# Cross attention and a mixture of experts on one core: two pairs per output projection, routing later, and two neighbouring tokens in each partition

## The chip, the cores and the metric

The kernel runs on 1 core of one Trainium2 chip. The metric is the device time of one execution in microseconds. Three runs of the kernel before gave 918.57, 921.76 and 923.59 us, a median of 921.76.

## The reference

There are 128 sequences of 64 tokens, each token a row of 128 numbers, and as many rows of context. Everything is fp32.

```python
x = x + xattn(layernorm(x), ctx, ctx, Wq, Wk, Wv, Wo, bo, mask)   # 16 heads of 64, causal, masked softmax
x = x + ffn(layernorm(x), ...)                                    # 8 experts, the best 2 for each token

def ffn(x):
    z = layernorm(x) * g + b
    probs = softmax(z @ rW + rb); top-2 of 8, weights normalized to sum 1
    hid = gelu(z @ W1[e] + b1[e]); out_e = hid @ W2[e] + b2[e]
    return x + sum over the two chosen experts of weight * out_e
```

## The kernel before

A *pair* is two sequences, 128 tokens: one token in each partition. There are 64 pairs, in 16 groups of four; `xs` keeps all tokens in SBUF from the first load to the last store, one pair in one slice `xs[:, n, :]`. Loads of x and context and the stores of the output go group by group, 256 KB each, through the queue of SyncE (`load_next`, `store`); one packet is one token's row, 512 bytes.

The attention of one pair n = 4g + i goes like this on TensorE (`group`, from L1066): every second pair an input unit `P` (transposes of the normalized rows and of the context, for two pairs at a time); the first half of the values `V0`; the scores; the projection of the pair before last (`project`, L1004); then key units `K0` to `K3` (they make queries and keys of the pairs after next) with the transposes `T0`, `T1` of the last pair's probabilities between them; the second half of the values `V1`; and the last pair's attention product (`attend`, L992). Values and keys are split products: three float32r matmuls, high by high, low by high and high by low (L899, L900, L903). Scores, attention product and projection are plain fp32 products, and each of those is two passes, a weight load and a matmul each.

Units go through a ring of five PSUM banks in the order of `ORDER` (made by `pair_units`, L45). A unit waits until the unit five places earlier has been copied out of its bank (`ring_free`). ScalarE does most of these copies, in a fixed order of its own (`group`, L780): input copy, first half of the exponential, `V0`, `K0`, second half of the exponential, `T0`, `K1`, `T1`, the mask seeds of the next scores with `K2` and `K3` between them, `V1`, and the two copies `O0`, `O1` of the attention product into `oT`. VectorE (`group`, L1449) makes the low part of the inputs (L1251), subtracts the row maximum from the scores (`shift_half`), adds the projected rows to `xs` (`add_attention`) and normalizes the probabilities (`normalize_half`). Every engine takes its instructions strictly in the order of the code, and a wait holds all behind it. The third matmul of `V1` waits for the copies of `T1` and for the banks of `O0` and `O1` (`heads_free`, L986).

`project` takes the transposed heads `oT` of one pair as the stationary operand, eight blocks of 128 x 128, and streams `wo_s` past them, 128 columns each: 8 products, 16 passes a pair. The result has tokens in partitions.

The routing of the group before runs along in pairs 1 to 3: statistics (VectorE, pair 1), normalizing (GpSimd), four transposes `RZ` (TensorE, in the middle of pair 2) and their copy (ScalarE), router product `RL` (end of pair 2), the top-2 choice `route_a` (VectorE, at the start of pair 3, before the scores are shifted), the counting product `RX` (TensorE, middle of pair 3), and slot numbers `route_c` (VectorE, before the normalizing). GpSimd then scatters rows to the experts' lists in HBM, one indirect DMA of 128 rows at a time, over the following group.

After the last group a tail finishes pairs 62 and 63. Then the expert stage goes over 71 tiles of 256 tokens (load, transposes, up, gelu, down, scatter back), and the last part adds the results to `xs` and stores it.

Of the kernel before, what the change touches and what calls it, by code (L numbers as in the profile page):

```python
# [104 lines left out]
def xattn_ffn_kernel(nc, x, ctx_in, mask, Wq, Wk, Wv, Wo, bo, ln_g, ln_b, rW, rb, W1, b1, W2, b2, out):  # L107
# [24 lines left out]
    x_t = x.rearrange("(n two) s d -> (two s) n d", two=2)  # L132
    c_t = ctx_in.rearrange("(n two) s d -> (two s) n d", two=2)
    out_t = out.rearrange("(n two) s d -> (two s) n d", two=2)
# [3 lines left out]
    with ExitStack() as es:  # L138
# [19 lines left out]
        oT = sb("oT", [P, H // 2, P])  # L158
# [125 lines left out]
        o_ps = bank[7]  # L284
        vec_at, rb_at, b1_at = (bank[7][:, at:at + n] for at, n in ((0, E * FC + 2), (32, E), (64, E * FC)))
# [22 lines left out]
        att_ps = sem("att_ps")  # L308
        att_ok = sem("att_ok")
# [37 lines left out]

        def aligned_loop(engine, first, end):

            return nc.Fori(first, end, engines=[engine], head_slot={engine: 0})  # L350
# [4 lines left out]
        assert DONE <= ADD_FROM and len(ADD_AT) == FG and NT == 71  # L355

# [28 lines left out]
        def _(sp):  # L385
            sp.dma_start(xs[:, 0:GP, :], x_t[:, 0:GP, :]).then_inc(ld_x, 16)
            sp.dma_start(wq_s, Wq.rearrange("d (a n) -> d a n", a=2)).then_inc(ld_w[0], 16)
            sp.dma_start(wk_s, Wk.rearrange("d (a n) -> d a n", a=2)).then_inc(ld_w[1], 16)
            sp.dma_start(c_in[:, :, :], c_t[:, 0:GP, :]).then_inc(ld_c, 16)
# [6 lines left out]
            sp.dma_start(xs[:, GP:2 * GP, :], x_t[:, GP:2 * GP, :]).then_inc(ld_x, 16)  # L396
# [14 lines left out]
            def load_next(gr, g, last=False):  # L411

                sp.wait_ge(unit, gr.done("P0"))
                sp.dma_start(c_in[:, :, :], c_t[:, bass.ds(g * GP + GP, GP), :]).then_inc(ld_c, 16)
                if not last:
                    sp.wait_ge(st_ok, 9 * g + 18)
                    sp.dma_start(xs[:, bass.ds(g * GP + 2 * GP, GP), :],
                                 x_t[:, bass.ds(g * GP + 2 * GP, GP), :]).then_inc(ld_x, 16)
# [43 lines left out]
            def store(g):  # L462
                sp.wait_ge(fin, FIN * g + FIN)
                sp.dma_start(out_t[:, g * GP:g * GP + GP, :], xs[:, g * GP:g * GP + GP, :]).then_inc(stored, 16)
# [242 lines left out]
        def _(act):  # L707
# [6 lines left out]
            def input_unit(gr, name, par):  # L714
# [3 lines left out]
                act.activation(in_h[par][:, :, :], ps.rearrange("p (w t) -> p w t", w=2), ACT.Copy).then_inc(act_ev, 1)  # L718
# [44 lines left out]
            def heads_unit(gr, name):  # L763
# [3 lines left out]
                act.activation(oT[:, :, S * b:S * b + S], ring[gr.bank(name)].rearrange("p (j q) -> p j q", q=S),  # L767
                               ACT.Copy).then_inc(act_ev, 1)

# [10 lines left out]
            def group(g, first=False, last=False):  # L780
                gr, r = group_of(g, first, last), g - 1
                for i in range(GP):
# [16 lines left out]
                    if i == 2 and not first:  # L799
                        r_unit(gr)  # L800
# [11 lines left out]
                    if not (first and i == 0):  # L812
                        for b in range(2):
                            heads_unit(gr, f"O{i}{b}")
                    if i == 3 and not first:
# [80 lines left out]
        def _(pe):  # L896
# [107 lines left out]
            def project(n, taken):  # L1004

                pe.wait_ge(act_ev, taken)
                if isinstance(n, int) and n == 0:
# [3 lines left out]
                else:  # L1011
# [54 lines left out]
            def group(g, first=False, last=False):  # L1066
                gr, r = group_of(g, first, last), g - 1
                kept = start if first else group_of(0, True) if isinstance(g, int) and g == 1 else group_of(g - 1)
                for i in range(GP):
# [10 lines left out]
                    if not (first and i < 2):  # L1080
                        project(n - 2, gr.done(f"O{i - 1}1", 0) if i else kept.done("O31", 0))
# [10 lines left out]
                    if i == 2 and not first:  # L1092
                        r_transposes(gr, r)
# [11 lines left out]
                    if i == 2 and not first:  # L1105
                        r_logits(gr)
# [15 lines left out]
            project(NP - 2, group_of(NG - 1, last=True).done("O31", 0))  # L1122
# [4 lines left out]
            project(NP - 1, tail.done("O01", 0))  # L1127
# [61 lines left out]
        def _(dve):  # L1189
# [58 lines left out]
            def input_unit(gr, name, par):  # L1248

                dve.wait_ge(act_ev, gr.done(name, 0))  # L1250
                dve.tensor_tensor(in_l[par][:, :, :], ring[gr.bank(name)].rearrange("p (w t) -> p w t", w=2),  # L1251
                                  in_h[par][:, :, :].bitcast(F32), ALU.subtract).then_inc(dve_ev, 1)

            def add_attention(n):
                dve.wait_ge(att_ps, n + 1)
                dve.tensor_tensor(xs[:, n, :], o_ps[:, 0:D], xs[:, n, :], ALU.add).then_inc(att_ok, 1)
# [192 lines left out]
            def group(g, first=False, last=False, tables=None):  # L1449
# [3 lines left out]
                for i in range(GP):  # L1453
# [8 lines left out]
                    if i == 3 and tables is not None:  # L1462
                        tables()
# [12 lines left out]
                    if not (first and i < 2):  # L1476
                        if i == 2:
                            dve.wait_ge(bo_ok, g + 1)
                        add_attention(n - 2)
# [4 lines left out]
                    if i == 3 and not first:  # L1484
                        dve.wait_ge(unit, gr.done("RX"))
# [209 lines left out]
```

## Time and profile before

| | us |
|---|---|
| runs | 918.57, 921.76, 923.59 (median 921.76) |
| profiled execution, its own time | 920.67 |
| its span | 918.9 |
| one group of four pairs (431.04 to 472.22) | 19.50 + 21.68 |
| mean granted TensorE clock | 0.971 |

| engine | busy us | share of the span |
|---|---|---|
| TensorE matmul | 847.0 | 92% |
| TensorE weight load | 745.8 | 81% |
| VectorE | 738.5 | 80% |
| ScalarE | 608.7 | 66% |
| GpSimd | 509.6 | 55% |

Times are microseconds from the span's start. In the rows PE is TensorE's matmul, PEld its weight load, DVE VectorE, ACT ScalarE, POOL GpSimd, and SP SyncE; L1014 is line 1014 of the kernel. The end of a matmul is modelled and matmuls overlap, so the spacing of their starts is read and not their length. A row of several instructions (x16) gives the first one's start and the time to the last one's end.

### The profile page before, as it was taken

What the parts mean: (1) busy time and instruction counts of PE and PEld (TensorE: products, weight loads), DVE (VectorE), ACT (ScalarE), POOL (GpSimd) and SP (SyncE); (2) the same over time, 40 slices, a digit from 0 to 9 for tenths busy, and PEclk for the clock granted to TensorE, in tenths of its full rate; (3) what the DMA queues carried; (4) which work ended last, traced back from release to release, by engine and by line L of the source; (5) the groups of instructions that cost most, each with busy time, mean ns of one, the idle gap of its engine ahead of it and who ended that gap; (6) DMA issues with size and microseconds to landing.
All of it is one profiled execution on the core that took longest, in us unless ns stands there. A gap on an engine that the chain in (4) does not pass through costs nothing. (4 is left out here: it accounts for less than half of the span.)

```text
span 918.9 us, 35804 instructions
## 1 busy us (share of the span) xinstructions
PE 847.0 (92%) x13368; PEld 745.8 (81%) x13368; DVE 738.5 (80%) x2238; ACT 608.7 (66%) x1317; POOL 509.6 (55%) x608
## 2 busy tenths in 40 slices
PE   8999899999999999999999999999979878888970
PEld 6989798888988898888888898898867667777750
DVE  5877689898988989898988899998758786556774
ACT  5676677776777677766777677766736545455763
POOL 3732546374645536374644536463536777777771
PEclk9999999999999999999999999999989999998895
DMA  9200101011010101011010101000103253335866
GB/s 286 60 26 2 43 9 41 9 40 32 17 34 12 40 6 40 9 40 34 15 37 9 40 6 40 11 29 13 37 25 95 85 138 97 100 94 178 226 195 217
DMA packets 55671, 56.72 MB, mean 62 GB/s; under 512 B 7336, under 2 KB 48594, under 8 KB 55602
## 3 DMA queue, kind: packets, MB, share of 16 engines
q1 hardware_dynamic: 46651, 37.94, 14.7%
q0 software_dynamic: 8640, 17.84, 5.7%
q8 instruction: 35, 0.57, 0.3%
q14 instruction: 35, 0.28, 0.1%
q10 hardware_dynamic: 310, 0.08, 0.0%
HBM read 32.62 MB, written 23.23 MB: 61 GB/s over the span
## 5 line engine op out<-in xcount | busy, mean ns | idle before, releaser
L899 PE MATMUL bank<-in_h,Ah 128*128 128x256 f32 x654 | 208.7, 319 | 16.3 <-DVE Al L1562 15.7
L772 ACT ACTIVATE pr<-pr 128x512 f32<-128x512 f32 x128 | 80.8, 631 | 183.5 <-DVE pr L1265 183.5
L701 POOL DMA_INDIRECT mixed<-kf,ix_i x142 | 143.8, 1013 | 52.9 <-issue 38.1
L725 ACT ACTIVATE kf<-bank 128x512 f32<-128x512 f32 x256 | 157.2, 615 | 1.8 <-PE bank L903 0.9
L903 PE MATMUL bank<-in_h,Al 128*128 128x256 f32 x512 | 144.8, 283 | 0.0
L899 PEld LDWEIGHTS bank<-in_h,Ah 128*128 128x128 f32 x654 | 125.7, 192 | 23.3 <-DVE Al L1562 20.0
L900 PE MATMUL bank<-in_l,Ah 128*128 128x256 f32 x512 | 144.6, 282 | 0.0
L605 POOL DMA_INDIRECT slots<-zrow,slot_ix x120 | 122.5, 1021 | 36.7 <-issue 23.3
L1014 PE MATMUL bank<-wo_s,oT 128*128 128x128 f32 x1024 | 133.2, 284 | 2.4 <-ACT oT L767 2.4
L540 POOL TENSOR_TENSOR idle_p<-half 128x1 f32<-128x1 f32 x121 | 41.1, 342 | 167.3 <-DVE slot_ix L1356 144.6
L1275 DVE TENSOR_TENSOR pr<-pr,ri 128x512 f32<-128x512 f32 x128 | 126.2, 986 | 4.4
L1014 PEld LDWEIGHTS bank<-wo_s,oT 128*128 128x128 f32 x1024 | 120.9, 194 | 6.9 <-ACT oT L767 2.7
L1263 DVE TENSOR_REDUCE mx<-bank 128x8 f32<-128x512 f32 x128 | 87.5, 683 | 26.2 <-PE bank L1030 26.1
L545 POOL TENSOR_TENSOR rs<-ve,half 128x4 f32<-128x4 f32 (+1 forms) x32 | 43.5, 1360 | 101.9 <-DVE ve L1204 76.8
L900 PEld LDWEIGHTS bank<-in_l,Ah 128*128 128x128 f32 x512 | 98.1, 192 | 0.0
L903 PEld LDWEIGHTS bank<-in_h,Al 128*128 128x128 f32 x512 | 97.3, 190 | 0.0
L1157 PE MATMUL bank<-kf,pr 128*128 128x128 f32 x568 | 86.0, 297 | 12.0 <-ACT pr L850 12.0
L1265 DVE TENSOR_TENSOR pr<-bank,mx 128x512 f32<-128x512 f32 x128 | 88.5, 692 | 4.4
L1157 PEld LDWEIGHTS bank<-kf,pr 128*128 128x128 f32 x568 | 72.1, 199 | 23.1 <-ACT pr L850 17.5
L1030 PEld LDWEIGHTS bank<-kf 64*64 64x64 f32 x4096 | 67.5, 137 | 23.9 <-issue 23.9
L1271 DVE TENSOR_REDUCE sm<-pr 128x8 f32<-128x512 f32 x128 | 86.6, 676 | 0.0
L999 PEld LDWEIGHTS bank<-pT,vf 64*64 64x64 f32 x4096 | 66.3, 136 | 19.7 <-issue 18.7
(190 smaller groups left out, 1921.4 us busy)
## 6 DMA issues: line engine op xcount, KB each, us to landing
kf<-slots SPq DMA_DIRECT2D x71, 130.0 KB, 2.1
kf<-mixed SPq DMA_DIRECT2D x12, 512.0 KB, 5.2
xs<-in_x_dram SPq DMA_DIRECT2D x16, 256.0 KB, 3.3
c_in<-in_ctx_dram SPq DMA_DIRECT2D x16, 256.0 KB, 3.0
out_dram<-xs SPq DMA_DIRECT2D x16, 256.0 KB
mixed<-kf,ix_i POOLq DMA_INDIRECT x142
vf<-mixed SPq DMA_DIRECT2D x4, 512.0 KB, 4.4
slots<-zrow,slot_ix POOLq DMA_INDIRECT x120
```

What stands on the lines that cost most here:

```text
L605: pool.indirect_dma_start(out=slots, out_offset=bass.IndirectOffsetOnAxis(ap=ix[:, k, t:t + 1], axis=0), in_=rows[:, t, :], in_offset=None ...
L701: pool.indirect_dma_start(out=mixed, out_offset=bass.IndirectOffsetOnAxis(ap=ix_i[buf][:, j:j + 1], axis=0), in_=y_sb[buf][:, j, :], in_of ...
L725: act.activation(kfs[par][:, 2 * u:2 * u + 2, :], ring[gr.bank(name)].rearrange("p (h t) -> p h t", h=2), ACT.Copy).then_inc(act_ev, 1)
L899: pe.matmul(ps, lh, rh, start=True, stop=False)
L900: pe.matmul(ps, lh, rl, start=False, stop=False)
L903: return pe.matmul(ps, ll, rh, start=False, stop=True)
L1014: last = pe.matmul(o_ps[:, 0:D], oT[:, j, :], wo_s[:, j, :], start=(j == 0), stop=(j == H // 2 - 1))
L1157: last = pe.matmul(into[:, j, :], hid[deep][:, c, j * P:(j + 1) * P], w_f[deep][:, c * D:(c + 1) * D], start=False, stop=(c == FC - 1), sk ...
L1263: dve.reduce_max(mx[:, par, hs], src, AX_X).then_inc(sm_st, 1)
L1265: dve.tensor_tensor(by_seq(par, t), src, mx[:, par, hs].unsqueeze(2).to_broadcast([P, 8, S]), ALU.subtract).then_inc(shifted, 1)
L1271: dve.reduce_sum(sm[:, par, hs], by_seq(par, t), AX_X).then_inc(sm_st, 1)
L1275: dve.tensor_tensor(by_seq(par, t), by_seq(par, t), ri[:, par, hs].unsqueeze(2).to_broadcast([P, 8, S]), ALU.mult).then_inc(probs, 1)
```

## The change

Three things are changed together.

The projection runs only in the odd pairs, for the two pairs that are ready (`project_two`). It has `wo_s` as the stationary operand and streams `oT` of both pairs, now 256 columns wide. Its result has the output's columns in partitions and tokens along the row, so ScalarE copies it to `oD` (`turned_copy`) and TensorE turns it back with two transposes (`project_back`). VectorE then adds both pairs at once (`add_two`). In the odd pairs ScalarE takes the second half of the exponential and this copy ahead of the key copy `K0`. After the last group `project_last` does both of the last pairs with `oT` as the stationary operand.

The routing is later: `RZ` stands at the end of pair 2, `RL` in pair 3 after the scores; VectorE shifts the scores of pair 3 first, then does `route_a`, the normalizing, and after that `route_c` and the additions.

A partition holds two neighbouring tokens of a block of 256, so that x, context and output move in packets of 1 KB. The transposes of the inputs then come out with even and odd tokens apart, and the two copies of the input unit put them in order while they write (`in_order`, `as_read`). The two transposes back take every second column of `oD`.

```diff
-    routing = {2: ["RZ"], 3: ["RX"]}.get(i, [])
-    return p + [v[0], k[0], t[0], k[1], t[1]] + routing + [k[2], k[3], v[1]] + o + (["RL"] if i == 2 else [])
+    logits, ranks, rows = (["RL"], ["RX"], []) if i == 3 else ([], [], ["RZ"] if i == 2 else [])
+    return p + [v[0]] + logits + [k[0], t[0], k[1], t[1]] + ranks + [k[2], k[3], v[1]] + o + rows
...
-    x_t = x.rearrange("(n two) s d -> (two s) n d", two=2)
+    x_t = x.rearrange("b s d -> (b s) d").rearrange("(m p t) d -> p m (t d)", p=P, t=2)
...
-        oT = sb("oT", [P, H // 2, P])
+        oT = sb("oT", [P, H // 2, 2 * P])
+        oD = sb("oD", [P, 2 * P])
...
+        turned_ps, rows_ps = bank[7][:, 0:2 * P], bank[7][:, 2 * P:4 * P]
...
+        def as_read(ps):
+            return ps.rearrange("p (w t q) -> p w t q", w=2, t=2)
+
+        def in_order(t):
+            return t[:, :, :].rearrange("p w (q t) -> p w t q", t=2)
...
-                act.activation(in_h[par][:, :, :], ps.rearrange("p (w t) -> p w t", w=2), ACT.Copy).then_inc(act_ev, 1)
+                act.activation(in_order(in_h[par]), as_read(ps), ACT.Copy).then_inc(act_ev, 1)
...
+            def turned_copy(m):
+                act.wait_ge(prj_ps, m)
+                act.activation(oD[:, :], turned_ps, ACT.Copy).then_inc(prj_ok, 1)
...
-                    if keyed:
-                        key_unit(gr, f"K{i}0")
-                    exp_half(n, par, 1)
+                    if i % 2 == 1 and not (first and i == 1):
+                        exp_half(n, par, 1)
+                        turned_copy(2 * g + i // 2)
+                        if keyed:
+                            key_unit(gr, f"K{i}0")
+                    else:
+                        if keyed:
+                            key_unit(gr, f"K{i}0")
+                        exp_half(n, par, 1)
...
-            def project(n, taken):
+            def project_two(taken, first=False):
                 pe.wait_ge(act_ev, taken)
...
-                for j in range(H // 2):
-                    last = pe.matmul(o_ps[:, 0:D], oT[:, j, :], wo_s[:, j, :], start=(j == 0), stop=(j == H // 2 - 1))
-                last.then_inc(att_ps, 1)
+                for j in range(H // 2):
+                    last = pe.matmul(turned_ps, wo_s[:, j, :], oT[:, j, :], start=(j == 0), stop=(j == H // 2 - 1))
+                last.then_inc(prj_ps, 1)
+
+            def project_back(n, m, first=False):
+                pe.wait_ge(prj_ok, m)
+                if not first:
+                    pe.wait_ge(att_ok, n)
+                for t in range(2):
+                    last = pe.transpose(rows_ps[:, t * P:(t + 1) * P], oD[:, :].rearrange("p (q t) -> p t q", t=2)[:, t, :], ident[:, :])
+                last.then_inc(att_ps, 2)
...
-                    if not (first and i < 2):
-                        project(n - 2, gr.done(f"O{i - 1}1", 0) if i else kept.done("O31", 0))
+                    if i == 3 and not first:
+                        r_logits(gr)
+                    projects = i % 2 == 1 and not (first and i == 1)
+                    if projects:
+                        project_two(gr.done(f"O{i - 1}1", 0), first=first)
...
                     if not (first and i == 0):
                         t_half(gr, f"T{i}0", n - 1, 1 - par, 0)
+                    if projects:
+                        project_back(n - 3, 2 * g + i // 2, first=first)
...
-                    if i == 2 and not first:
-                        r_transposes(gr, r)
...
-                        r_logits(gr)
+                        r_transposes(gr, r)
...
-            project(NP - 2, group_of(NG - 1, last=True).done("O31", 0))
...
-            project(NP - 1, tail.done("O01", 0))
+            project_last(tail.done("O01", 0))
...
-                    if i == 3 and not first:
-                        dve.wait_ge(unit, gr.done("RL"))
-                        route_a(r, ring[gr.bank("RL")], dve_ev, gr.done("RL", 1), first=second)
...
                     shift_half(n, par, 0)
                     shift_half(n, par, 1)
...
-                        add_attention(n - 2)
+                    if i == 3 and not first:
+                        dve.wait_ge(unit, gr.done("RL"))
+                        route_a(r, ring[gr.bank("RL")], dve_ev, gr.done("RL", 1), first=second)
+                    normalize_half(n, par, 0)
+                    normalize_half(n, par, 1)
+                    if i == 3 and not first:
+                        dve.wait_ge(unit, gr.done("RX"))
+                        route_c(r, ring[gr.bank("RX")], dve_ev)
...
+                        add_two(n - 3)
                     if i == 1 and not first:
                         dve.wait_ge(att_ok, GP * g)
                         norm_stats(lambda t: xs[:, r * GP + t, :], norm[1], s1_ok, r)
                         twice_normed(r)
-                    if i == 3 and not first:
-                        dve.wait_ge(unit, gr.done("RX"))
-                        route_c(r, ring[gr.bank("RX")], dve_ev)
-                    normalize_half(n, par, 0)
-                    normalize_half(n, par, 1)
```

## Rows read from the trace of the kernel before

**Rows 1.** The page's table of engines: busy us, share of the span, instructions.

```profile
PE 847.0 (92%) x13368; PEld 745.8 (81%) x13368; DVE 738.5 (80%) x2238; ACT 608.7 (66%) x1317; POOL 509.6 (55%) x608
```

**Rows 2.** Stretches of one group: length, each engine's busy us, clock, DMA share, GB/s.

```profile
431.04:450.54 19.50, 19.50 (x368) 17.45 (x369) 17.82 (x47) 14.78 (x31) 13.97 (x16) 1.00 0.15 44
450.54:472.22 21.68, 21.53 (x395) 19.14 (x389) 18.19 (x54) 14.99 (x31) 7.95 (x11) 1.00 0.03 9
```

**Rows 3.** Timeline of TensorE, pairs 0 and 1: start, us, what.

```profile
433.37 2.05 PE L1014 MATMUL bank<-wo_s,oT 128*128 128x128 f32 x16
...
439.53 0.47 PE L903 MATMUL bank<-Vh,in_l 128*128 128x512 f32 x1
439.93 0.29 PE L999 MATMUL bank<-pT,vf 64*64 64x64 f32 x4
...
443.03 2.05 PE L1014 MATMUL bank<-wo_s,oT 128*128 128x128 f32 x16
444.84 0.36 PE L899 MATMUL bank<-in_h,Ah 128*128 128x256 f32 x1
...
449.13 0.39 PE L903 MATMUL bank<-Vh,in_l 128*128 128x512 f32 x1
449.45 1.16 PE L999 MATMUL bank<-pT,vf 64*64 64x64 f32 x64
```

**Rows 4.** Timeline of VectorE, pairs 1 and 3.

```profile
443.40 0.69 DVE L1263 TENSOR_REDUCE mx<-bank 128x8 f32<-128x512 f32 x1 [0.95 <-PE bank L1030]
...
446.06 0.28 DVE L1256 TENSOR_TENSOR xs<-bank,xs 128x128 f32 x1
...
462.18 0.19 DVE L1297 TENSOR_TENSOR rt<-bank,rb_sum 128x32 f32<-128x32 f32 x1 [1.67 <-PE bank L952]
...
465.18 0.69 DVE L1263 TENSOR_REDUCE mx<-bank 128x8 f32<-128x512 f32 x1
...
469.56 0.68 DVE L1271 TENSOR_REDUCE sm<-pr 128x8 f32<-128x512 f32 x1
...
472.71 0.86 DVE L1193 BATCH_NORM_STATS2 st<-xs 128x6 f32<-128x128 f32 x4
```

**Rows 5.** Timeline of ScalarE, pairs 0 and 1.

```profile
438.67 0.62 ACT L753 ACTIVATE pT<-bank 128x512 f32<-128x512 f32 x1
...
444.85 0.63 ACT L772 ACTIVATE pr<-pr 128x512 f32<-128x512 f32 x1 [2.09 <-DVE pr L1265]
...
447.82 0.62 ACT L753 ACTIVATE pT<-bank 128x512 f32<-128x512 f32 x1
```

**Rows 6.** Timeline, 453.04 to 453.14, weight loads and matmuls of the projection.

```profile
452.93 0.30 PEld L1014 LDWEIGHTS bank<-wo_s,oT 128*128 128x128 f32 x2
452.93 0.38 PE L1014 MATMUL bank<-wo_s,oT 128*128 128x128 f32 x1
```

**Rows 7.** Timeline, 461.19 to 461.24, weight loads and matmuls of the router product.

```profile
461.08 0.30 PEld L952 LDWEIGHTS bank<-rW_g,z2T 128*128 128x128 f32 x2
461.09 0.39 PE L952 MATMUL bank<-rW_g,z2T 128*128 128x8 f32 x2
```

**Rows 8.** Timeline of TensorE, pair 2.

```profile
456.68 0.60 PE L982 MATMUL bank<-ident,pr 128*128 128x128 f32 x4
457.11 0.60 PE L936 MATMUL bank<-ident,zrow 128*128 128x128 f32 x4
...
459.99 1.16 PE L999 MATMUL bank<-pT,vf 64*64 64x64 f32 x64
```

**Rows 9.** DMA issues: KB each, median us from issue to landing.

```profile
xs<-in_x_dram SPq DMA_DIRECT2D x16, 256.0 KB, 3.3
```

**Rows 10.** Timeline of ScalarE and VectorE, the input copies of pair 2.

```profile
451.72 0.67 ACT L718 ACTIVATE in_h<-bank 128x512 fp32r<-128x512 f32 x1
...
453.38 0.69 DVE L1251 TENSOR_TENSOR in_l<-bank,in_h 128x512 fp32r<-128x512 f32 x1
```

**Rows 11.** Timeline of TensorE after the last group.

```profile
676.97 3.78 PE L1014 MATMUL bank<-wo_s,oT 128*128 128x128 f32 x16 [1.19 <-ACT oT L767]
```

More of the change, by code:

```diff
@@ L346, in xattn_ffn_kernel, with twos @@
         block = es.enter_context(nc.Block())
+        def twos(rows):
+            return rows.rearrange("p (m t) d -> p m (t d)", t=2)
         def aligned_loop(engine, first, end):
@@ L814, in group @@
                             heads_unit(gr, f"O{i}{b}")
+                    if i == 2 and not first:
+                        r_unit(gr)
                     if i == 3 and not first:
@@ L1002, in attend @@
                                 last.then_inc(unit, 1)
-            def project(n, taken):
+            def project_two(taken, first=False):
                 pe.wait_ge(act_ev, taken)
-                if isinstance(n, int) and n == 0:
+                if first:
                     pe.wait_ge(ld_w[3], 16)
@@ L1010, in project, with project_last @@
                     pe.wait_ge(w1_ok, 3)
-                else:
-                    pe.wait_ge(att_ok, n)
-                for j in range(H // 2):
-                    last = pe.matmul(o_ps[:, 0:D], oT[:, j, :], wo_s[:, j, :], start=(j == 0), stop=(j == H // 2 - 1))
-                last.then_inc(att_ps, 1)
+                for j in range(H // 2):
[4 more added lines that the diff above has]
+                if not first:
+                    pe.wait_ge(att_ok, n)
+                for t in range(2):
+                    last = pe.transpose(rows_ps[:, t * P:(t + 1) * P], oD[:, :].rearrange("p (q t) -> p t q", t=2)[:, t, :], ident[:, :])
+                last.then_inc(att_ps, 2)
+            def project_last(taken):
+                pe.wait_ge(act_ev, taken)
+                pe.wait_ge(att_ok, NP - 2)
+                for t in range(2):
+                    for j in range(H // 2):
+                        last = pe.matmul(rows_ps[:, t * P:(t + 1) * P],
+                                         oT[:, j, :].rearrange("p (q t) -> p t q", t=2)[:, t, :], wo_s[:, j, :],
+                                         start=(j == 0), stop=(j == H // 2 - 1))
+                last.then_inc(att_ps, 2)
             def scores_ready(n, i, keys):
@@ L1250, in input_unit, with add_two @@
                 dve.wait_ge(act_ev, gr.done(name, 0))
[L1251 to L1256, printed above, removed]
+                dve.tensor_tensor(in_order(in_l[par]), as_read(ring[gr.bank(name)]),
+                                  in_order(in_h[par]).bitcast(F32), ALU.subtract).then_inc(dve_ev, 1)
+            def add_two(n):
+                dve.wait_ge(att_ps, n + 2)
+                two = xs[:, bass.ds(n, 2), :]
+                dve.tensor_tensor(two, rows_ps.rearrange("p (t d) -> p t d", d=D), two, ALU.add).then_inc(att_ok, 2)
             def shift_half(n, par, t):
@@ L1475, in group @@
                         dve.tensor_copy(bc_wide[:, :], bc.to_broadcast([P, P])).then_inc(vec_ok, 1)
-                    if not (first and i < 2):
-                        if i == 2:
+                    if i == 3 and not first:
[6 more added lines that the diff above has]
+                        route_c(r, ring[gr.bank("RX")], dve_ev)
+                    if i == 3 and tables is not None:
+                        tables()
+                    if i % 2 == 1 and not (first and i == 1):
+                        if i == 3:
                             dve.wait_ge(bo_ok, g + 1)
-                        add_attention(n - 2)
+                        add_two(n - 3)
                     if i == 1 and not first:
@@ L1613, in _ @@
             weights(1, 1, expert_of(1))
[L1614 removed]
+            add_two(NP - 2)
             destinations(0, 0)
```

28 lines of the change are left out of this document (12 added, 16 removed).

## The prediction

> **What bounds the kernel now.** I read the page's table of engines first [rows 1]: TensorE is busy for 92% of the span, VectorE 80%, ScalarE 66%. Then the stretches of one group of four pairs [rows 2]: its halves last 19.50 and 21.68 us at the full granted clock, TensorE is busy in all of the first and all but 0.15 us of the second, so up to about 690 us TensorE's queue sets the time, and an edit there is worth what it takes from that queue. The chain that ended last names the expert stage, but that stage starts when attention ends, so what attention loses is added at the end.
>
> Third, the timelines of TensorE and ScalarE, for what lies close behind. In a pair VectorE starts on the scores 0.37 us after TensorE has passed them (443.03, then 443.40 [rows 3, 4]); ScalarE had stood idle for 2.09 us for the first exponential (444.85 [rows 5]), and its queue is strict: value copy, key copy, second exponential, transposed half, key copy, transposed half, one after another. The last of these copies ends at 438.67 + 0.62 = 439.29 in pair 0 and at 448.44 in pair 1 [rows 5]. TensorE's third value product (L903) waits for it, since the attention product reads pT. In pair 0 it began at 439.53, 0.24 after the copy; in pair 1 at 449.13, 0.69 after it [rows 3]. So the slack is 0 in one pair and 0.45 in the other: **ScalarE's copies are hardly hidden, and what hides them is TensorE's own work in that pair.**
>
> **The change part by part.** All sums are against the profiled execution, 920.67 us with a span of 918.9; the median of the runs is 921.76, 1.09 above it.
>
> *Even pairs (0 and 2) lose their projection.* It takes 443.03 to 444.84, 1.81 us for 16 passes, 0.113 each [rows 3]. About 0.10 of it, the first weight load after the scores (no second matmul for over 0.21 after the first [rows 6], 0.113 later), moves to the first key product, so TensorE has 1.71 less to do. But the copies do not come earlier by that. Counted from the end of the scores, the last copy ends at 448.44 - 443.03 = 5.41 in pair 1, where VectorE was free when the scores came; L903 can start 0.24 later, at 5.65, and attention 0.32 after that (449.13 to 449.45), at 5.97. Before, attention started at 439.93 - 433.37 = 6.56 in pair 0, and in pair 2 at 459.99 - 452.93 = 7.06, of which 0.43 are the four routing transposes (456.68 to 457.11) that are only moved [rows 3, 6, 8]: 6.63. So an even pair gains 0.59 or 0.66, not 1.71. The rest becomes a wait on ScalarE, and behind the waiting instruction stands TensorE's whole queue.
>
> *Odd pairs (1 and 3) do both projections.* Eight fp32 products of 256 columns, in 16 passes, replace 2 x 16 passes of 128. What a pass of 256 columns costs no row shows. The lower bound is 0.113, if the columns still fit under their weight load: passes of 8 columns in the router product follow each other as those of 128 do. The upper bound is twice 0.113. The starts tell which is nearer. Of two loads that fill 0.30 us, each 0.19 long, the second begins 0.11 after the first, here at 453.04; up to 453.14 no second matmul has started [rows 6]: 128 columns hold the array for 0.10 us or more. Of the 8-column products the second matmul has started by 461.24, 0.05 after its load at 461.19 [rows 7]. So the 0.10 is the columns' own time, 0.8 ns or more each; 256 of them take 0.21. I take 0.213, and 16 x 0.213 + 0.10 = 3.51. That is 1.70 more than the one projection that stood there. The two transposes back add 2 x 0.11 (four in 0.43 [rows 8]): +1.92 for an odd pair. In all, two pairs' projection costs TensorE 3.51 + 0.22 + 0.10 = 3.83 against 3.62: **halving the weight loads buys nothing, because the columns take as long as the loads did.**
>
> The Trainium skill, "Perfetto Trace Analysis", section Engine Utilization, has the array's output rate only halved for FP32_LOW_HIGH, which over two passes is one column a cycle in each. By that a pass of 256 columns would stay near 0.113 and the pair of projections near 1.9; the starts above speak against it. It is rival 1.
>
> *The copy turned_copy and its wait.* One more ScalarE copy of 256 columns, behind the second exponential; TensorE still has a key product and four transposes to do before it needs it, about a quarter of the 4.29 us from 444.84 to 449.13, so 1.1 [rows 3]; the copy is no longer than the 0.62 of one with 512 columns [rows 5]. At 0.213 a pass that hides it: the second exponential is over at 0.37 + 2.66 + 0.63 = 3.66 after the scores, the products at 3.51. VectorE's one addition of 256 columns stands for two of 128 that take 0.28 each [rows 4], worth 0 to 0.28 on VectorE, off the path.
>
> *The later routing.* In pair 3 VectorE now turns to the scores first and does route_a, then the normalizing, then route_c. TensorE's L903 of pair 3 needs the bank that route_c frees. VectorE's chain from the end of the scores: 0.37 + 2.66 (two shifts, 443.40 to 446.06) + 3.00 (462.18 to 465.18) + 3.15 (469.56 to 472.71) + about 0.35 for route_c's first steps = 9.53, and 0.24 until TensorE sees it [rows 4]. TensorE gets there after 0.90 (router product, 8 x 0.113) + 3.51 + 4.29 (444.84 to 449.13) + 0.22 + about 0.2 (rank products) = 9.12 [rows 3]. That is a wait of 0.65; I take 0.4, as a part of L903's 0.24 is also in the 4.29. The router product and transposes themselves only move. The slot numbers leave VectorE about 3 us later; GpSimd, which takes them for its scatters, is busy for 7.95 of 21.68 us in this half [rows 2] and hides that.
>
> *Two tokens in each partition.* Loads of x and context are not waited for in the loop; a load of 256 KB in 512-byte packets lands in 3.3 us [rows 9]. The last store alone is on the path: 0 to 1.6 us (half of 3.3). I take 0, as the bytes are the same. The Trainium skill, "DMA: Bandwidth & Descriptors", section Specifications, puts the smallest transfer for line rate at 512 B, by which the doubling wins nothing. The input copies now write every second element. No row shows such a write; bounds are no cost, and twice the 0.67 (ScalarE) and 0.69 (VectorE) of these copies [rows 10], which stand between the transposed input and the first key product. I take none: the copies go element by element either way.
>
> *The end.* The projection of pair 62 at half clock (3.78 for 2.05 [rows 3, 11]) leaves the chain before the tail, and 16 more passes come to its end: -3 to +3 us, taken as 0.
>
> *Sum.* A group: 2 x 1.92 - 0.59 - 0.66 + 0.4 = +2.99. Groups 1 to 14: 41.9. Group 0 has one such pair of pairs (1.92 - 0.66 = 1.3), group 15 another (1.3). Together +44.5: 920.67 + 44.5 = 965 us.
>
> **The rivals.** *1. Columns at half that price.* A pass costs 0.113, two projections 1.9. For it: 8 and 128 columns have the same spacing. Against it: rows 6. Pair 1 then waits for turned_copy (needed 1.9 + 1.1 = 3.0 after the scores, ready 3.66 + 0.62 = 4.28 after them) and pair 3 for VectorE's chain as above, since that does not shorten. Pair 1 costs 0.1 + 0.22 + 1.28 = 1.6 in place of 1.92; a group +2.7, 960 us.
> *2. The even pairs' cover holds.* The copies run ahead by more than pair 1 shows, and even pairs gain all 1.71. Then a group is 2 x 1.92 - 2 x 1.71 - 0.35 (what 0.59 and 0.66 have above 0.45, the waits in pairs 0 and 2 that go), with no wait in pair 3: +0.1, about 922 us. Against it: the 0.24 in pair 0 with the projection still there.
> *3. Both at once, the faster side.* Projection cheap and the copies in time: a group loses 2 x (1.71 - 0.3) + 0.35 = 3.2, which VectorE (17.82 and 18.19 of 41.18 us busy [rows 2]) allows: 920.67 - 47 = 874 us. It decides from a pass under about 0.12 us with TensorE not waiting in L903.
> *4. Strided copies cost double.* +1.1 to each half group's path from input to keys, about +30: 995 us.
>
> **How the numbers follow.** Forecast 0.60, its own range 946 to 982 (the wait in pair 3 from 0 to 0.65, the tail's 3 us, the even pairs' gain 0.3 larger or smaller). Rival 1 0.14, rival 2 0.10, rival 3 0.09, rival 4 0.07. About 0.5% is what a measurement of this kernel can tell from no change, 917.2 to 926.4. Faster: rival 3 and a quarter of rival 2, 0.12. Same: half of rival 2 and the edges of the others, 0.07. Slower: the rest, 0.81. The range is 916 to 985: it leaves out rivals 3 and 4 and little else.
>
> **What would show it.** L903 and the attention product behind it waiting for ScalarE's pT copy in every even pair, by about 1 us; groups of about 44 us instead of 41.2; the 16 passes of the projection spaced by 0.21; TensorE's busy share down, and 31 x (32 - 18) = 434 fewer matmuls. Wrong would be: passes spaced by 0.12 (the column price), no wait at L903 in even pairs (the cover), L718 or L1251 longer than now (the strided copies), or a wait at the input of the keys.

## The result and the profile after

The changed kernel takes 951.67 us (median of 10 runs, 947.24 to 956.08), the kernel before 919.69 (916.79 to 923.59): ratio 1.0342, 95% interval 1.0315 to 1.0369. It is slower by 32 us, inside the range, and 13 less than the 965 forecast. The profiled execution has a span of 948.5 us and took 950.26.

The page's table of engines, beside [rows 1]:

```profile
PE 858.9 (91%) x12934; PEld 733.5 (77%) x12934; DVE 720.3 (76%) x2206; ACT 634.4 (67%) x1348; POOL 499.0 (53%) x608
```

TensorE issues the 434 matmuls less that were forecast and is yet busy 12 us longer; its share falls all the same, because waits came in. Stretches of one group (pairs 2 and 3, then pairs 0 and 1), beside [rows 2]:

```profile
427.12:449.73 22.61, 21.89 (x380) 18.81 (x375) 16.56 (x48) 16.00 (x32) 8.43 (x12) 1.00 0.02 6
449.73:470.40 20.67, 20.08 (x354) 17.30 (x354) 17.15 (x52) 15.57 (x31) 12.88 (x16) 1.00 0.15 45
```

A group takes 43.28 us where it took 41.18. In both halves TensorE now stands still for 0.6 to 0.7 us. VectorE has less to do and waits for scores. Timeline of TensorE, pairs 0 and 1, beside [rows 3] (start, us, engine, line, in brackets the idle time before and what ended it):

```profile
451.01 1.20 PE L1073 MATMUL bank<-kf 64*64 64x64 f32 x64
452.37 0.38 PE L924 MATMUL bank<-in_h,Ah 128*128 128x256 f32 x1 [0.16 <-DVE in_l L1296]
...
456.38 0.46 PE L924 MATMUL bank<-Vh,in_h 128*128 128x512 f32 x1
456.68 0.40 PE L925 MATMUL bank<-Vl,in_h 128*128 128x512 f32 x1
457.51 0.47 PE L928 MATMUL bank<-Vh,in_l 128*128 128x512 f32 x1 [0.43 <-ACT pT L766]
457.91 1.16 PE L1024 MATMUL bank<-pT,vf 64*64 64x64 f32 x64
...
460.99 3.72 PE L1037 MATMUL bank<-oT,wo_s 128*128 128x256 f32 x16
464.36 0.47 PE L924 MATMUL bank<-in_h,Ah 128*128 128x256 f32 x1
...
465.70 0.40 PE L1046 MATMUL bank<-ident,oD 128*128 128x128 f32 x2
465.86 0.36 PE L924 MATMUL bank<-in_h,Ah 128*128 128x256 f32 x1
...
468.76 0.40 PE L925 MATMUL bank<-Vl,in_h 128*128 128x512 f32 x1
468.99 0.39 PE L928 MATMUL bank<-Vh,in_l 128*128 128x512 f32 x1
469.31 1.16 PE L1024 MATMUL bank<-pT,vf 64*64 64x64 f32 x64
```

Pair 0 has no projection, and its third V1 product (L928) comes 0.83 us after the second, where pair 1 takes 0.23: it waits for pT. (The 0.43 in brackets is only the part in which nothing was running any more.) Before, the same step took 0.30 in pair 0. In pair 1 the 16 passes of 256 columns take 3.37 us, 0.21 each. ScalarE in pair 0, beside [rows 5], and VectorE in pairs 0 and 1, beside [rows 4]:

```profile
453.68 0.63 ACT L791 ACTIVATE pr<-pr 128x512 f32<-128x512 f32 x1 [2.17 <-DVE pr L1311]
454.22 0.58 ACT L773 ACTIVATE vf<-bank 128x512 f32<-128x512 f32 x1
...
456.65 0.62 ACT L766 ACTIVATE pT<-bank 128x512 f32<-128x512 f32 x1
```

```profile
451.55 0.69 DVE L1296 TENSOR_TENSOR in_l<-bank,in_h 128x512 fp32r<-128x512 f32 x1
452.23 0.69 DVE L1309 TENSOR_REDUCE mx<-bank 128x8 f32<-128x512 f32 x1
...
461.11 0.69 DVE L1309 TENSOR_REDUCE mx<-bank 128x8 f32<-128x512 f32 x1 [2.58 <-PE bank L1073]
```

The last pT copy ends at 456.65 + 0.62 = 457.27, and L928 starts 0.24 later: the lag that [rows 3, 5] show in pair 0. It is ScalarE's seventh instruction since it stood idle. Pair 3 (same columns), with VectorE's chain that releases L928 there:

```profile
438.77 1.06 PE L977 MATMUL bank<-rW_g,z2T 128*128 128x8 f32 x8
439.68 3.70 PE L1037 MATMUL bank<-oT,wo_s 128*128 128x256 f32 x16
...
448.00 0.49 PE L928 MATMUL bank<-Vh,in_l 128*128 128x512 f32 x1
448.42 1.16 PE L1024 MATMUL bank<-pT,vf 64*64 64x64 f32 x64
```

```profile
438.89 0.69 DVE L1309 TENSOR_REDUCE mx<-bank 128x8 f32<-128x512 f32 x1 [3.41 <-PE bank L1073]
...
447.77 0.17 DVE L1393 TENSOR_TENSOR next_slot<-bank,next_slot 128x8 f32<-128x8 f32 x1
```

### The profile page after: what moved, and what is told of

Read it like the earlier page. It is cut to its first block, busy times and chain, and to the rows that moved or that the text cites. A ratio compares the mean times of both kernels' runs of the same rounds, so it can differ in the third digit from the quotient of the medians.

```text
span 948.5 us, 34922 instructions
## 1 busy us (share of the span) xinstructions
PE 858.9 (91%) x12934; PEld 733.5 (77%) x12934; DVE 720.3 (76%) x2206; ACT 634.4 (67%) x1348; POOL 499.0 (53%) x608
## 4 chain that ended last, share of the span: by engine, by line
PE 52%; DVE 16%; issue 11%; ACT 10%; POOL 5%; DMA 3%; SPq 1%; DVEq 1%; ACTq 1%; POOLq 0%
PE bank L1037 10%; PE bank L1073 7%; PE bank L928 7%; PE bank L1024 7%; PE bank L924 6%; PE bank L925 5%; POOL mixed L714 5%; ACT pT L766 3%; DVE pr L1311 3%; DVE mx L1309 3%; ACT kf L738 3%; PE bank L1007 3%; ACT vf L773 2%; DMA mixed<-kf,ix_i 1%; PE bank L977 1%
## 5 line engine op out<-in xcount | busy, mean ns | idle before, releaser
L924 PE MATMUL bank<-in_h,Ah 128*128 128x256 f32 x654 | 211.3, 323 | 28.4 <-DVE Al L1607 18.5
L714 POOL DMA_INDIRECT mixed<-kf,ix_i x142 | 141.5, 997 | 46.0 <-issue 37.2
L618 POOL DMA_INDIRECT slots<-zrow,slot_ix x120 | 122.5, 1021 | 43.2 <-issue 29.7
L928 PE MATMUL bank<-in_h,Al 128*128 128x256 f32 x512 | 144.7, 283 | 0.0
L925 PE MATMUL bank<-in_l,Ah 128*128 128x256 f32 x512 | 144.4, 282 | 0.0
L553 POOL TENSOR_TENSOR idle_p<-half 128x1 f32<-128x1 f32 x121 | 31.2, 260 | 167.8 <-DVE slot_ix L1402 159.2
L1037 PE MATMUL bank<-oT,wo_s 128*128 128x256 f32 x496 | 115.0, 385 | 0.0
L1321 DVE TENSOR_TENSOR pr<-pr,ri 128x512 f32<-128x512 f32 x128 | 106.1, 829 | 4.4
L1037 PEld LDWEIGHTS bank<-oT,wo_s 128*128 128x128 f32 x496 | 91.8, 190 | 12.3
L925 PEld LDWEIGHTS bank<-in_l,Ah 128*128 128x128 f32 x512 | 97.7, 191 | 0.8
L928 PEld LDWEIGHTS bank<-in_h,Al 128*128 128x128 f32 x512 | 97.2, 190 | 0.0
L1202 PE MATMUL bank<-kf,pr 128*128 128x128 f32 x568 | 84.1, 292 | 7.3 <-ACT pr L875 7.0
L1073 PEld LDWEIGHTS bank<-kf 64*64 64x64 f32 x4096 | 66.9, 136 | 23.9 <-issue 23.9
```

Source lines behind the costliest of these rows:

```text
L618: pool.indirect_dma_start(out=slots, out_offset=bass.IndirectOffsetOnAxis(ap=ix[:, k, t:t + 1], axis=0), in_=rows[:, t, :], in_offset=None ...
L714: pool.indirect_dma_start(out=mixed, out_offset=bass.IndirectOffsetOnAxis(ap=ix_i[buf][:, j:j + 1], axis=0), in_=y_sb[buf][:, j, :], in_of ...
L924: pe.matmul(ps, lh, rh, start=True, stop=False)
L925: pe.matmul(ps, lh, rl, start=False, stop=False)
L928: return pe.matmul(ps, ll, rh, start=False, stop=True)
L1037: last = pe.matmul(turned_ps, wo_s[:, j, :], oT[:, j, :], start=(j == 0), stop=(j == H // 2 - 1))
```

## Experiments

In every steady group (3 to 10) I compare the time from the start of the last of a pair's 64 score products to the first attention product ("the path"), and the start of the last group's first transposes: 637.2 in the kernel before, 669.6 in the changed one. All kernels with a ratio were timed against the kernel before on the same chip.

| path in us | pair 0 | pair 1 | pair 2 | pair 3 |
|---|---|---|---|---|
| before | 6.70 | 6.58 | 7.20 | 7.09 |
| after | 5.92 | 8.47 | 5.95 | 9.80 |

(Before, pair 2 held the four routing transposes; pair 3 of after holds the router product, 0.91.)

**1. ScalarE's copies early, in the changed kernel.** Pairs 0 and 2 only:

```diff
-  v[0], k[0], t[0], k[1], t[1]           # order of the banks, and TensorE's
+  v[0], t[0], t[1], k[0], k[1]
-  exp_half(0); value copy; key copy; exp_half(1); T0; key copy; T1     # ScalarE
+  value copy; T0; T1; exp_half(0); key copy; exp_half(1); key copy
```

> The changed kernel, but in pairs 0 and 2 TensorE turns the probabilities (both halves) right after the scores and ahead of the first key product, and ScalarE copies the values and both turned halves ahead of the first exponential, in the time in which it stood idle. Theory: pairs 0 and 2 of the changed kernel lose 1.06 and 1.10 us to waits on copies that stand late in ScalarE's queue (from the trace of after: 0.59 + 0.08 for pT, 0.16 to 0.22 for the value copy's bank, 0.22 for in_l). With the copies early these go: about 2.1 us a group, some 32 us in all, and part of the 1.4 us at in_l in the late groups: 951.7 - 34 = about 917 us; from the last scores to attention 4.9 us in pairs 0 and 2 where the changed kernel has 5.92. Rival: those pairs end with what VectorE and the exponentials do, whatever ScalarE's order: no change, 948 to 952.

916.53 us, ratio to the kernel before 0.9958 [0.9937, 0.9979]. The path falls from 5.92 to 4.74 in pairs 0 and 2; pairs 1 and 3 stay at 8.47 and 9.79. Timelines of TensorE (pair 0) and ScalarE:

```profile
433.77 0.40 PE L932 MATMUL bank<-Vl,in_h 128*128 128x512 f32 x1
434.01 0.39 PE L935 MATMUL bank<-Vh,in_l 128*128 128x512 f32 x1
434.33 1.16 PE L1031 MATMUL bank<-pT,vf 64*64 64x64 f32 x64
```

```profile
430.43 1.09 ACT L767 ACTIVATE pT<-bank 128x512 f32<-128x512 f32 x2 [0.90 <-PE bank L1014]
431.40 0.63 ACT L792 ACTIVATE pr<-pr 128x512 f32<-128x512 f32 x1
```

The third product follows the second after 0.24 again, as pT is ready at 431.52, 2.5 us ahead of it, and both copies lie in the time in which ScalarE waited for the first exponential. TensorE's products follow each other without a wait from the transposes on. So what the even pairs waited for was the place of these copies in ScalarE's queue (and of their transposes in TensorE's). This one edit gives back 35 us.

**2. The same in the kernel before**, all four pairs, with the projection behind the turned halves.

```diff
-  v[0], k[0], t[0], k[1], t[1]
+  v[0], t[0], t[1], k[0], k[1]
-  scores; project; K0; T0; K1; T1        # TensorE
+  scores; T0; T1; project; K0; K1
-  exp_half(0); value copy; K0; exp_half(1); T0; K1; T1                 # ScalarE
+  value copy; T0; T1; exp_half(0); K0; exp_half(1); K1
```

> The kernel before, with the same early order in all four pairs (turned halves, then projection, then keys; ScalarE's value and turned copies ahead of the exponentials). Theory: before, the projection stood where ScalarE's copies needed time, so only 0.14 (pair 0), 0.22 (pair 2) and 0.24 (pair 3) us a group were lost to waits; 0.6 a group, 919.7 - 9 = about 911 us. Together with the other run: what is left between them, some 6 us or 0.4 a group, is the price of the two-pair projection on TensorE itself. Rival: if order alone is worth 30 us whatever the projection, this kernel gains as much as the other, 890.

904.27 us, 0.9816 [0.9777, 0.9856]: faster than both. The halves of a group, as [rows 2]:

```profile
424.70:444.00 19.30, 19.27 (x368) 17.41 (x368) 17.61 (x47) 14.89 (x30) 13.37 (x16) 1.00 0.16 48
444.00:465.20 21.20, 21.09 (x396) 19.04 (x388) 17.90 (x53) 16.00 (x32) 8.04 (x11) 1.00 0.02 6
```

TensorE is busy in all but 0.1 us of either. The paths are 6.52, 6.53, 6.96 and 6.81, a sum of 26.8 against 27.6 before: 0.7 a group where 0.6 was expected, 9.9 us at the last group (627.3). The other 6 are behind it: from there to the end of the last projection 44.8 us instead of 49.3, and 1.5 after that. The expected 911 was off by these; the direction and the gain of a group were as expected. Together the two runs bear out the word "cover": moving copies is worth 0.7 a group while the projection stands in each pair, and 2.4 (1.18 and 1.21) once it is gone from the even ones. Between the two kernels 12 us are left: 0.4 a group in groups 3 to 10 (40.9 against 40.5), 3.2 in all, then 4.6 in groups 11 to 14, in which run 1 has the tables at the later place, and 4.7 from the last group's start on. All three parts of the change are in that; what the two-pair form costs by itself these runs do not separate.

**3. The later routing alone**, on the kernel before; projection, layout and tables as before. On VectorE, pair 3 (the bank order and the places of r_transposes, r_logits and r_unit are those of the change's diff):

```diff
-  route_a; shifts; add_attention; route_c; normalize
+  shifts; add_attention; route_a; normalize; route_c
```

> The kernel before with the later routing alone (projection pair by pair, old layout; the tables of the late groups stay where they were). Theory: in pair 3 VectorE's chain (shifts, addition, first routing part, normalizing, third part) then ends last: attention starts 9.8 to 10.1 us after the last scores as in the changed kernel, where TensorE alone would need 8.0 (7.09 and the router product's 0.91); less 0.2 that pair 2 gains: +1.6 to +1.9 a group, 942 to 947 us. In the changed kernel the long projection hides this. Rival: TensorE's queue sets pair 3 too and the move only takes waits away: 913 to 917.

947.89 us, 1.0300 [1.0258, 1.0342], a little above the expected 942 to 947. Pair 3's path is 10.31, where 9.8 to 10.1 was expected. TensorE's and VectorE's timelines there:

```profile
489.82 0.18 PE L964 MATMUL bank<-chosen_b,upper_b 128*128 128x32 bf16 x1 [1.17 <-DVE chosen_b L1317]
...
493.14 0.49 PE L903 MATMUL bank<-Vh,in_l 128*128 128x512 f32 x1 [0.97 <-DVE next_slot L1347]
```

```profile
483.53 0.69 DVE L1263 TENSOR_REDUCE mx<-bank 128x8 f32<-128x512 f32 x1 [2.84 <-PE bank L1030]
...
492.92 0.17 DVE L1347 TENSOR_TENSOR next_slot<-bank,next_slot 128x8 f32<-128x8 f32 x1
```

VectorE first stands idle for 2.84 us until the scores come, and then TensorE waits twice for it, for the chosen experts and for the bank. The rival, that moving the routing only takes waits away, is out by 30 us.

**4. The old routing under the two-pair projection.** The changed kernel with the routing and the tables back in their old places on every engine:

```diff
-  shifts; route_a; normalize; route_c; tables; add_two      # VectorE, pair 3
+  tables; route_a; shifts; route_c; normalize; add_two
-  attend; r_transposes           # TensorE, pair 2; r_logits in pair 3
+  T1; r_transposes; K2; K3; V1; attend; r_logits
```

> The changed kernel with the old place of the routing and of the tables on every engine; two-pair projection and layout stay. Later routing alone cost 28 us on the kernel before. Theory 1, the two parts cost the same time once: with a projection of 3.5 us in pair 3, TensorE and VectorE's chain there are about as long as each other, so old or new order makes little difference. With the old one the first routing part starts in VectorE's idle time but pushes the shifts back by 1.6 us, and the copy turned_copy with them, by 0.5 to 0.8: a group +0.4 to +0.6, less 4 to 5 for the tables: 951.7 + 7 - 4.5 = 954, 948 to 958. Theory 2, the later routing is what the change costs and the projection is free: 951.7 - 28 = 924.

1013.58 us, 1.1004 [1.0970, 1.1039]. Both theories fell. The rows that I had not looked at (VectorE, GpSimd and TensorE; pairs 1 and 2, with TensorE's first row from pair 0):

```profile
505.01 0.42 DVE L1302 TENSOR_TENSOR xs<-bank,xs 128x256 f32 x1
...
506.99 0.16 DVE L1249 TENSOR_SCALAR ve<-mv 128x4 f32<-128x4 f32 x1
```

```profile
507.31 1.69 POOL L558 TENSOR_TENSOR rs<-ve,half 128x8 f32<-128x8 f32 x1 [8.25 <-DVE ve L1249]
...
514.87 1.35 POOL L567 TENSOR_TENSOR zrow<-xp,rs 128x512 f32<-128x512 f32 x1 [1.45 <-DMA slots<-zrow,slot_ix]
```

```profile
490.58 0.38 PE L924 MATMUL bank<-in_h,Ah 128*128 128x256 f32 x1 [1.54 <-DVE in_l L1296]
...
516.37 0.63 PE L961 MATMUL bank<-ident,zrow 128*128 128x128 f32 x4 [2.69 <-POOL zrow L567]
```

The two-pair projection delivers its rows only late in the odd pair. VectorE adds them and takes the statistics, GpSimd then needs some 9 us (scatters among them) until zrow stands, and the old place of the four transposes, in the middle of pair 2, is ahead of that. In the kernel before the statistics were done at 448.06 and zrow at 456.93, just ahead of the transposes at 457.11 [rows 8]. A group of this run takes about 48.2 us, 4.9 more than in the changed kernel: pair 2's path is about 3.7 longer, and pair 0's 1.3, because TensorE waits there for in_l. In the changed kernel zrow stands at 434.81 and the transposes start at 436.39. So the later routing is not an addition to the two-pair projection but what it needs. Alone the one costs 28 us and the other 93; together 32, because the long projection in pair 3 runs beside VectorE's chain, and the later transposes come when zrow is there.

**5. Half the passes**, in project_two:

```diff
-  for j in range(H // 2):
+  for j in range(H // 4):
```

> The changed kernel with half of the projection's passes: the last four of the eight chunks are left out of the sum, 8 passes of 256 columns in place of 16. It stands for a projection of half the price. Theory: TensorE has 1.68 less to do in pairs 1 and 3, but in pair 1 it then waits 0.8 to 0.9 for turned_copy behind the second exponential (ready 3.96 after the last scores, needed at 3.2), and in pair 3 VectorE's chain holds attention at 9.7 to 9.8 after the scores: -0.8 to -1.0 a group, about 938 us. By the working of the forecast's rival 1: -0.3 a group, 947. If nothing else is close behind: -3.3 a group, 901.

This leaves out the last four of the eight chunks of the sum, so the attention's result is not the reference's, and other rows come to the experts. 947.89 us, 1.0299 [1.0259, 1.0339]; the last group's start is the better measure: 661.3, 8.3 us earlier. Pair 1's path falls from 8.47 to 7.78, pair 3's from 9.80 to 9.78. TensorE, pairs 1 and 3:

```profile
459.43 0.50 PE L1046 MATMUL bank<-ident,oD 128*128 128x128 f32 x2 [0.79 <-ACT oD L787]
...
481.76 0.18 PE L989 MATMUL bank<-chosen_b,upper_b 128*128 128x32 bf16 x1 [0.38 <-DVE chosen_b L1363]
...
485.09 0.50 PE L928 MATMUL bank<-Vh,in_l 128*128 128x512 f32 x1 [0.99 <-DVE next_slot L1393]
```

TensorE has 1.68 less to do in each odd pair and gets 0.69 in one and 0.02 in the other; the rest turns into waits for turned_copy and for VectorE. The order of these limits was as expected (-0.7 a group where -0.8 to -1.0 stood, -0.3 by the forecast's rival 1). A projection at half the price would have saved little.

**6. The tables where they were.** The changed kernel, VectorE, pair 3:

```diff
-  shifts; route_a; normalize; route_c; tables; add_two
+  tables; shifts; route_a; normalize; route_c; add_two
```

> The changed kernel with VectorE's tables of groups 11 to 14 put back ahead of the scores of pair 3, where they stood before the change. Theory: behind the normalizing they push the input split in_l of the next pair 0 back, so that TensorE waits there for 1.65 us in place of 0.38 (from the trace of after; four halves of 21.5 to 21.96 us for 20.67, 0.8 to 1.3 each), while ahead of the scores of pair 3 VectorE is idle for 3.41 us: -4 to -5 us, about 947. Rival: their place is indifferent, or ahead of the scores they push back the shifts of pair 3 by as much: 950 to 953.

949.46 us, 1.0313 [1.0274, 1.0353], which overlaps the changed kernel's interval. TensorE in the changed kernel, pair 0 of a late group; and two halves of this run:

```profile
581.99 1.16 PE L1073 MATMUL bank<-kf 64*64 64x64 f32 x64
584.59 0.38 PE L924 MATMUL bank<-in_h,Ah 128*128 128x256 f32 x1 [1.44 <-DVE in_l L1296]
```

```profile
535.20:555.90 20.70, 20.10 (x354) 17.26 (x354) 16.48 (x50) 15.52 (x31) 12.71 (x16) 1.00 0.16 45
643.20:666.90 23.70, 22.02 (x382) 18.83 (x375) 20.25 (x55) 16.12 (x32) 8.52 (x11) 1.00 0.02 6
```

The halves of pairs 0 and 1 are back at 20.7 (21.5 to 22.0 in the changed kernel), so the wait at in_l was the tables'. But the halves that now hold the tables are 0 to 0.3 longer, and the last 1.2 (22.44 in the changed kernel). The last group starts 2.7 us earlier, of which only 1.3 come after the start of group 2: the expected 4 to 5 were not there.

**7. Straight into rows.** project_two in the form of project_last; turned_copy and project_back go:

```diff
-  pe.matmul(turned_ps, wo_s[:, j, :], oT[:, j, :], ...)
+  for t in range(2):
+      pe.matmul(rows_ps[:, t * P:(t + 1) * P], <every second column of oT[:, j, :], from t>, wo_s[:, j, :], ...)
```

> The changed kernel with the two-pair projection in the other form: the context as the stationary operand (every second column of it), Wo moving, 32 passes of 128 columns straight into rows, no copy by ScalarE and no transposes back. Theory, a pass costs what its columns or its load cost, 0.113 for 128 columns: 32 x 0.113 + 0.1 = 3.72 for 16 x 0.21 + 0.1 + 0.24 = 3.70; so pair 1 the same within 0.1 and pair 3, held by VectorE, too: 950 to 953 us. If the turned copy or the transposes back were on the path: 945 to 948. If a weight load of every second column takes twice as long: +50 or more.

958.60 us, 1.0412 [1.0377, 1.0447]. Pair 1's path is 8.55, 0.08 longer, pair 3's the same, as expected; pair 2's is 0.12 longer, and a steady group takes 43.47 for 43.28. The last group starts 3.4 later. Most of that is one pause of TensorE ahead of group 2, for nothing that the profile shows, which the changed kernel's profile does not have:

```profile
105.01 0.43 PE L951 MATMUL bank<-ident,z 128*128 128x128 f32 x2 [2.88 <-issue]
```

From the last group's start to the end it is 284.0 for 278.9, so that the whole is 6 us above what was expected; but runs 1, 5, 6 and 8 have 280.4 to 283.7 there, so most of these 5 us are no sign of this form. In the steady groups, copy and transposes back cost no more than the passes that they save. The weight loads of this form, and below them those of the changed kernel, from the pages:

```profile
L1039 PEld LDWEIGHTS bank<-wo_s,oT 128*128 128x128 f32 x992 | 119.3, 196 | 1.1
```

```profile
L1037 PEld LDWEIGHTS bank<-oT,wo_s 128*128 128x128 f32 x496 | 91.8, 190 | 12.3
```

**8. Old packets.** The changed kernel with the three views of the tensors in memory as they were, one token in a partition:

```diff
-  x.rearrange("b s d -> (b s) d").rearrange("(m p t) d -> p m (t d)", p=P, t=2)   # and ctx_in, out
+  x.rearrange("(n two) s d -> (two s) n d", two=2)
```

> The changed kernel with x, context and output moved as before, in packets of 512 bytes with one token in a partition; the tile work is untouched, so tokens are taken in another order than the reference's and the experts get other rows. What is read is the time up to the last group's first transposes (669.6 in after) and the last store. Theory: no load is waited for in the loop and the last store is as long: +-0.5 at the last group, 951.7 +-2 in all. Rival: the longer packets gain time, then this kernel is 5 us or more slower.

The rest of the kernel is as in the changed one, so it takes the tokens in another order than the reference, and the experts get other rows. 951.38 us, 1.0328 [1.0296, 1.0360], the last group at 669.8. 12,287 more packets change nothing: the load lands in 3.4 us with either, and in the kernels before and after the last addition ends 2.75 and 2.63 us ahead of the end (VectorE, after):

```profile
945.18 0.69 DVE L1655 TENSOR_TENSOR xs<-kf,xs 128x512 f32<-128x512 f32 x1
```

## Why the prediction was right, and where its sizes were off

The direction and the mechanism hold: pair 1 pays for the columns of the second projection, pair 3 for them and for VectorE's later routing, of which either alone would ask nearly as much, and even pairs get back only what ScalarE's copies allow. Its sum for a group, +2.99, was measured at +2.10. Term by term:

- *The column price* (0.213 a pass): 0.21. Halving the weight loads bought nothing; with the carry of about 0.1 into the next key product and the two transposes back (0.16, and 0.08 in the refill ahead of them), two pairs' projection takes 3.37 + 0.1 + 0.24 = 3.7. Rival 1 is out by that 0.21. The Trainium skill, "Perfetto Trace Analysis", section Engine Utilization, halves the array's rate of 307.2 G elem/s for FP32_LOW_HIGH; spread over a product's two passes that makes an estimate of 0.11 a pass, as in the forecast, and taken for each pass one of 0.21. The trace agrees with the second, 0.21. By run 5, half the price would have given 0.7 a group.
- *Pair 1* (+1.92): 8.47 - 6.58 = +1.89.
- *Even pairs* (-0.59 and -0.66): 5.92 - 6.70 = -0.78 in pair 0, and 5.95 - 7.20 = -1.25 in pair 2, which is -0.82 without the 0.43 of the four transposes that moved. This step was undersized by 0.35 a group. The wait at L928 is 0.6 (0.83 for 0.23), where about 1 us was forecast; waits of some 0.2 each stand ahead of it, at in_l and at the third key product (454.85), whose bank waits for the late value copy. I had set 5.65 us from the end of the scores to L903, read from pair 1 of the kernel before. There VectorE took the scores 0.37 after their end [rows 3, 4]; now it takes them 0.12 after it in pair 1 (461.11 against 460.99) and 0.09 in pair 0, and L928 starts at 5.37. Why pair 1 was no measure for the others stands below the list.
- *Pair 3* (+1.92 + 0.4): 9.80 - 7.09 - 0.91 = +1.80. This term was oversized by 0.5. Half of that is the wait, 0.15 in place of 0.4 (L928 0.29 after L925 and attention 0.42 after L928, for 0.23 and 0.32 in pair 1), because VectorE's chain takes 9.00 us from the end of the scores to next_slot, 0.5 less than my 9.53. The other half was left out of the sum: in pair 3 of the kernel before, the products around the last key product start 0.24 later than elsewhere in the stream (469.04, 469.29, 469.52, where 0.12 apart is usual), and that went. That the chain binds was right, as runs 3 and 5 show; in the changed kernel TensorE and VectorE reach L928 of pair 3 within 0.2 us of each other, and half the passes (run 5) shorten this pair by 0.02 only.
- *A step not in the sum*: the moved tables make TensorE wait for in_l ahead of the keys of pair 0, by 1.1 to 1.5 us (1.44 in the row of run 6), which lengthens three halves by 0.8 to 1.3, and pair 0 of the last group by 0.6. The prediction counts waits at the input of the keys among the signs of an error, and this is one. In every steady group in_l also comes 0.2 late for the first key product; that cost nothing, as pT was later still.
- *The layout and the packets* (0 each): the copies take 0.65 and 0.69 us, for 0.67 and 0.69 before [rows 10], and run 8 shows the same for the packets. The Trainium skill, "DMA: Bandwidth & Descriptors", section Specifications, sets 512 B as enough for line rate. Run 8 agrees: a load lands in 3.4 us with either packet, and the times are 951.38 and 951.67.
- *The ends*: group 0 lost 3.7, not 1.3; its first half had a granted clock of 0.84 for 0.91. From the last group's start on it is 278.9 for 281.7, -2.8 and not +1.3, at a mean granted clock of 0.94 for 0.92. That is 4.1 off, more than the 3 us allowed for the tail; but as the runs that share this end differ by as much (280.4 to 283.7 in runs 1, 5, 6 and 8), no cause can be read from it.

Pair 1 of the kernel before was no measure for the even pairs because of what VectorE does there just ahead of the scores:

```profile
440.22 2.23 DVE L1275 TENSOR_TENSOR pr<-pr,ri 128x512 f32<-128x512 f32 x1
```

This normalizing takes 0.7 to 1.3 us elsewhere. At this place it takes 2.2 in each of the groups 3 to 14, beside GpSimd's addition L573 (440.59 to 441.89 here), and the lag goes with it: VectorE takes pair 1's scores 0.31 to 0.47 after their end in the groups where this instruction takes 2.2 us, in groups 12 to 14 of the changed kernel too, and 0.12 to 0.21 after it in all other groups of both kernels. The even pairs of the changed kernel have no such instruction ahead of their scores. What keeps VectorE from 442.45, where this one ends, to 443.40, 0.37 after the scores, no run shows.

Added up at the last group's start: +32.4, where the forecast had 43.2. The eight steady groups 3 to 10 give 16.6 of it (forecast 23.9), groups 11 to 14 11.6 (12.0, by luck: the tables that I left out fill up what the pairs lack), group 0 3.7 (1.3), and groups 1 and 2 only 0.6 (6.0). In these the kernel before lost time of its own: the second half of group 1 took 24.1 us, against 22.75 now, and the first half of group 2 ran at a granted clock of 0.92, against 1.00 now. The 24.1 hold a pause of TensorE ahead of group 2, for nothing that the profile shows:

```profile
99.72 0.43 PE L927 MATMUL bank<-ident,z 128*128 128x128 f32 x2 [2.97 <-issue]
```

Runs 2, 3, 5 and 7 have one of 2.25 to 3.08 us there, the changed kernel and runs 1, 4, 6 and 8 none. What decides it stays open. If the other executions are like the profiled ones, the 32 us hold a gain of about 3 that none of the three changes was meant to give; and differences of 3 us between these kernels are better read from the steady groups.

The rivals: 2 fell with L928's wait, 3 with it and the column price, 4 with the copies' durations. Rival 2's number, 922, is what run 1 comes near to (917), and for its reason: once the copies are out of the way, the even pairs gain all that the odd pairs lose.

## What to carry to other kernels

Before work of two stages is joined in one, ask what it covers in the stage that loses it: the gain there ends at the next engine's queue, and the order in that queue (what could run in its idle time and doesn't) can be worth more than the change. Price a batched product by its columns as well as by its loads, from the starts in the trace. And follow a later result to its last reader on every engine: here a part that costs 28 us by itself saved 62 beside the other.

## What the runs showed of the hardware

A pass of an fp32 product takes 0.11 us with 8 columns (461.09 to 462.00 for 8 passes in the kernel before) and with 128, and 0.21 with 256, all at the full granted clock. A weight load of every second column costs hardly more than that of neighbouring ones: 196 ns (run 7), for 190 (wo_s in the changed kernel) and 194 (oT in the kernel before). 32 such passes of 128 columns take 3.79 us (464.02 to 467.81 in run 7) where 16 take 1.81 in [rows 3], 0.118 a pass for 0.113. An instruction of 512 columns that writes every second element takes as long as the same one with neighbouring elements: 0.65 us for 0.67 on ScalarE, 0.69 for 0.69 on VectorE.
